# Adjacency rows swept up and down, with each loaded block used in two products

### What is the reference?

```python
h = relu(layernorm(x)); x = x + relu(adj @ (h @ W0) + b0)
h = relu(layernorm(x)); h = relu(adj @ (h @ W1) + b1)
                        x = x + relu(adj @ (h @ W2) + b2)
h = relu(layernorm(x)); t = adj @ h
                        x = x + h @ K0 + t @ K1 + (2 * (adj @ t) - h) @ K2 + b3
h = relu(layernorm(x)); x = x + ((adj @ h) / adj.sum(-1, keepdims=True)) @ W3
```

### What was edited?

The target rows and source columns are cut into eight segments of 512 nodes, and `adj` into 8 x 8 blocks of 512 x 512, each loaded as two halves. Odd products (sweeps) go through the segments in the opposite order. A block below the diagonal of a sweep's order is multiplied into its own sweep's row and then, while its split halves are still there, into the same row of the next sweep, into a second accumulator (`next_acc`) that is put by in `part` and added when that row's turn comes. The two halves of the last diagonal block serve the first of the next sweep too. Only the first row of the first sweep is multiplied unsplit. The state now lies with nodes on partitions; the weight is multiplied onto the aggregated sums `z` at the end of each row, and mean, centering, variance and scaling of the layernorm are done by VectorE and ScalarE. All loops are written out. `adj` and `x` come in a matching layout.

```diff
-SEG = 1024
+SEG = 512
+HALVES = 2
+TILE = SEG * SUBS // HALVES
-WHOLE = [15, 31]
-RAW_SLOTS = 6
-SPLIT_SLOTS = 5
+RAW_SLOTS = 5
+SPLIT_SLOTS = 8
+OWN_BANKS = 3
+NEXT_BANKS = 2
+OUT_BANKS = 3
+LAG = 5
+HELD = 3
+LOOK_AHEAD = 4
+SUMMED = {(0, 6): range(8), (0, 7): range(8), (1, 2): range(3), (1, 3): range(4), (1, 4): range(5),
+          (1, 5): range(6), (2, 4): range(4), (2, 5): range(5), (3, 6): range(7), (3, 7): range(8),
+          (4, 1): range(1), (4, 2): range(2), (4, 3): range(3)}
+NORM = [("mean", 4), ("center", 4), ("square", 5), ("deviation", 6), ("inverse_deviation", 6),
+        ("normed", 7), ("high", 8), ("low", 8)]
 STEPS = {
+    0: [("evacuate", 0), ("weight", 2), ("bias", 3), ("residual", 3)] + NORM,
+    1: [("evacuate", 0), ("weight", 2), ("bias", 3), ("high", 4), ("low", 4)],
+    2: [("evacuate", 0), ("weight", 2), ("bias", 3), ("residual", 3)] + NORM
+       + [("turn", 9), ("turned", 10), ("keep", 11), ("kept", 12)],
+    3: [("evacuate", 0), ("turn", 2), ("keep", 2), ("high", 3), ("low", 3), ("kept", 3)],
+    4: [("evacuate", 0), ("weight", 2), ("residual", 3)] + NORM,
+    5: [("evacuate", 0), ("weight", 2), ("divide", 3)],
 }
+def seg_at(s, i):
+    return i if s % 2 == 0 else SEGS - 1 - i
+
+def own_order(s):
+    if s == 0:
+        order = []
+        for i in range(SEGS):
+            late = [i - 1] if 0 < i < SEGS - 1 else []
+            order += [(i, k) for k in range(SEGS) if k not in late] + [(i, k) for k in late]
+        return order
+    return [(1, 1), (2, 2), (0, 0), (1, 0), (2, 0), (2, 1)] + [
+        (i, k) for i in range(3, SEGS - 1) for k in [i] + list(range(i))] + [
+        (SEGS - 1, k) for k in range(SEGS)]
+
+def block_order():
...
+    for s in range(SWEEPS):
+        left = own_order(s)
+        while left:
+            i, k = left.pop(0)
+            ending = s < SWEEPS - 1 and i == SEGS - 1 and len(left) <= HELD
+            while held and not ending and len(blocks) >= ended[held[0][0], held[0][2]] + LAG:
+                take()
+            while len(held) >= HELD + (1 if ending else 0):
+                take()
+            blocks.append((s, i, k, False))
+            if s < SWEEPS - 1 and k < i:
+                held.append((s, i, k))
...
+for s, i in OWN_ENDED:
+    for step, later in STEPS[s]:
+        place(OWN[s, i][1] + later, step, s, i)
...
+            def evacuate(s, i):
+                if not copied(s, i):
+                    dve.wait_ge(item_done, OWN[s, i][1] + 1)
+                    wait_z_free(dve, s, i)
+                    dve.wait_ge(part_ready, NEXT_BEGUN.index((s - 1, SEGS - 1 - i)) + 1)
+                    nc.vector.tensor_tensor(z_of(s, i), own_bank(s, i), columns(part, seg_at(s, i)),
+                                            ALU.add).then_inc(row_summed, 1)
...
+            def weight(s, i):
+                wait_evacuated(pe, s, i)
+                wait_out_bank("weight", s, i)
+                for c in range(SUBS):
+                    step = nc.tensor.matmul(by_sub(out_bank("weight", s, i))[:, c, :],
+                                            by_sub(z_of(s, i))[:, c, :], WEIGHT[s], start=True, stop=True)
+                step.then_inc(bank_filled, 1)
...
+            def item(at):
...
+                for t in range(TILE // SEG):
...
+                    if n in SPLIT_COUNT:
+                        g_h, g_l = (g[p % 2][:, at_k:at_k + P] for g in (g_high, g_low))
+                        nc.tensor.matmul(acc, g_h, a_high[:, SLOT[n], rows], start=first, stop=False)
+                        nc.tensor.matmul(acc, g_h, a_low[:, SLOT[n], rows], start=False, stop=False)
+                        step = nc.tensor.matmul(acc, g_l, a_high[:, SLOT[n], rows], start=False, stop=last)
                     else:
+                        step = nc.tensor.matmul(acc, part[:, at_k:at_k + P], raw_tile(n)[:, rows],
+                                                start=first, stop=last)
+                step.then_inc(item_done, 1)
```

More of the change, by code:

```diff
@@ L35 @@
 ALU = mybir.AluOpType
+AXIS = mybir.AxisListType
 N = 4096
 P = 128
-BANK = 512
-SEG = 1024
+SEG = 512
 SEGS = N // SEG
-TILES = N // P
-SUB = SEG // P
-PRODUCTS = 6
+SUBS = SEG // P
+HALVES = 2
+TILE = SEG * SUBS // HALVES
+SWEEPS = 6
 EPS = 1e-5
-WEIGHTS = 7
-BIASES = 4
-WHOLE = [15, 31]
-SPLIT = [j for j in range(TILES) if j not in WHOLE]
-RAW_SLOTS = 6
-SPLIT_SLOTS = 5
[L53 to L56, removed]
@@ L85 @@
[L85 to L94, removed]
@@ L96 @@
[L96 to L112, removed]
@@ new lines, with empties @@
+    4: [("evacuate", 0), ("weight", 2), ("residual", 3)] + NORM,
+    5: [("evacuate", 0), ("weight", 2), ("divide", 3)],
+}
+FILLS = ("weight", "turn", "keep", "degree")
+def empties(step, s):
+    return (step in ("turned", "kept", "divide", "keep_degree") or step == "bias"
+            or step == "residual" and s == 4 or step == "low" and s == 3)
+def seg_at(s, i):
[10 more added lines that the diff above has]
+        (SEGS - 1, k) for k in range(SEGS)]
@@ new lines, in block_order, with take @@
+def block_order():
+    blocks, held, ended = [], [], {}
+    def take():
+        s, i, k = held.pop(0)
+        blocks.append((s, i, k, True))
+    for s in range(SWEEPS):
[10 more added lines that the diff above has]
+                held.append((s, i, k))
+            if not any(other == i for other, _ in left):
+                ended[s, i] = len(blocks)
+    return blocks
@@ new lines @@
+ITEMS = [(s, i, k, ahead, h) for s, i, k, ahead in block_order() for h in range(HALVES)]
+WHOLE_ROW = (0, 0)
+LOADS, LOAD_OF, FIRST, FINAL = [], [], [], []
+for at, (s, i, k, ahead, h) in enumerate(ITEMS):
+    key = (s - 1, SEGS - 1, SEGS - 1, h) if s and i == k == 0 else (s, i, k, h)
+    if key not in LOADS:
+        LOADS.append(key)
+        FIRST.append(at)
+        FINAL.append(at)
+    LOAD_OF.append(LOADS.index(key))
+    FINAL[LOAD_OF[-1]] = at
+SPLIT = [n for n, (s, i, k, h) in enumerate(LOADS) if (s, i) != WHOLE_ROW]
@@ new lines @@
+SPLIT_COUNT = {n: m + 1 for m, n in enumerate(SPLIT)}
+ADDED = [n for n, (s, i, k, h) in enumerate(LOADS) if k in SUMMED.get((s, i), ())]
+ADDED_COUNT = {n: m + 1 for m, n in enumerate(ADDED)}
+SUMS = {}
+for n in ADDED:
+    SUMS.setdefault(LOADS[n][:2], []).append(n)
+SUM_ORDER = list(SUMS)
+SLOT, BEFORE, SPLIT_AT = {}, {}, {}
+_held = [None] * SPLIT_SLOTS
+_at = 0
+for n in SPLIT:
+    slot = min(range(SPLIT_SLOTS), key=lambda c: -1 if _held[c] is None else FINAL[_held[c]])
+    SLOT[n], BEFORE[n] = slot, _held[slot]
+    _held[slot] = n
+    _at = max(_at, FIRST[n] - LOOK_AHEAD, 0 if BEFORE[n] is None else FINAL[BEFORE[n]] + 1)
+    assert _at <= FIRST[n]
+    SPLIT_AT.setdefault(_at, []).append(n)
@@ new lines, with place @@
+OWN, NEXT = {}, {}
+for at, (s, i, k, ahead, h) in enumerate(ITEMS):
+    group = (NEXT if ahead else OWN).setdefault((s, i), [at, at])
+    group[1] = at
+OWN_BEGUN, NEXT_BEGUN = list(OWN), list(NEXT)
+OWN_ENDED = sorted(OWN, key=lambda g: OWN[g][1])
+assert OWN_ENDED == [(s, i) for s in range(SWEEPS) for i in range(SEGS)]
+assert sorted(NEXT, key=lambda g: NEXT[g][1]) == NEXT_BEGUN
+assert all(OWN[g][1] < NEXT[g][1] for g in NEXT)
+STEPS_AT = {}
+def place(at, *step):
+    STEPS_AT.setdefault(at, []).append(step)
@@ new lines @@
+for c in range(SEGS):
+    for step in ("mean", "center", "square", "deviation"):
+        place(2 * c - 8, step, START, c)
+    for step in ("inverse_deviation", "normed"):
+        place(2 * c - 5, step, START, c)
+    for step in ("high", "low"):
+        place(2 * c + 1, step, START, c)
+for s, i in OWN_ENDED:
+    for step, later in STEPS[s]:
+        place(OWN[s, i][1] + later, step, s, i)
+for s, i in NEXT_BEGUN:
+    place(NEXT[s, i][1], "put_by", s, i)
+for s, i in SUM_ORDER:
+    at = next(a for a, those in SPLIT_AT.items() if SUMS[s, i][-1] in those)
+    place(at, "fold", s, i)
+    place(at + 2, "degree", s, i)
+    place(at + 3, "keep_degree", s, i)
@@ new lines, with filled_by @@
+BEGIN, END = min(STEPS_AT), max(STEPS_AT) + 1
+IN_ORDER = [step for at in range(BEGIN, END) for step in STEPS_AT.get(at, ())]
+FILLED = [step for step in IN_ORDER if step[0] in FILLS]
+FILL_COUNT = {step: u + 1 for u, step in enumerate(FILLED)}
+def filled_by(step, s, i):
+    if step == "keep_degree":
+        return ("degree", s, i)
+    if step in ("turned",) or step == "low":
+        return ("turn", s, i)
+    if step == "kept":
+        return ("keep", s, i)
+    return ("weight", s, i)
+assert [filled_by(*step) for step in IN_ORDER if empties(*step[:2])] == FILLED
@@ L121, in build, with ended_count, copied, evacuated_count @@
+def ended_count(s, i):
+    return OWN_ENDED.index((s, i)) + 1
+def copied(s, i):
+    return s == 0 or i == SEGS - 1
+def evacuated_count(s, i):
+    return sum(copied(*g) == copied(s, i) for g in OWN_ENDED[:ended_count(s, i)])
+def norm_count(kind, i):
+    return SEGS * NORMED.index(kind) + i + 1
+def column_count(p, i):
+    return (p - (p > 4)) * SEGS + i + 1
```

(125 more changed lines are left out.)

602 lines of the change are left out of this document (252 added, 350 removed).

### What does the profiler show before the change?

The page is one execution under the profiler, slowest core; times in us unless marked ns, Lnnn a source line. Parts: engine busy times, 40 slices in busy tenths (PEclk is TensorE's granted clock), DMA queues, the critical chain, the costliest instruction groups (busy, mean ns, idle before and its releaser), DMA issues.

```text
span 1222.2 us, 17773 instructions
## 1 busy us (share of the span) xinstructions
PE 1207.1 (99%) x5376; PEld 954.0 (78%) x5376; DVE 1040.0 (85%) x930; ACT 888.2 (73%) x1030; POOL 3.0 (0%) x10
## 2 busy tenths in 40 slices
PE   7999999999999999999999999999999999999997
PEld 5778878787887887787878778778777787877875
DVE  3899998988988998888876878779887989898996
ACT  6877777777777767777867677767677677777774
POOL 0000000000000000000000000000000000000000
PEclk9999999999999999999999999999999999999999
DMA  7799998989999998798888899899988989899994
GB/s 273 268 334 349 359 333 315 339 320 343 344 340 347 343 338 311 259 315 289 295 303 292 316 340 344 315 351 319 323 303 305 311 281 345 296 334 327 353 330 158
DMA packets 106315, 386.92 MB, mean 317 GB/s; under 512 B 11936, under 2 KB 11936, under 8 KB 106272
## 3 DMA queue, kind: packets, MB, share of 16 engines
q1 hardware_dynamic: 104976, 382.25, 87.6%
q0 software_dynamic: 576, 2.10, 0.5%
q10 hardware_dynamic: 720, 2.03, 0.5%
HBM read 384.24 MB, written 2.10 MB: 316 GB/s over the span
## 4 chain that ended last, share of the span: by engine, by line
PE 96%; DVE 1%; DMA 1%; ACT 1%; issue 1%; POOL 0%; DVEq 0%; POOLq 0%; SPq 0%; ACTq 0%
PE acc L659 79%; PE acc L570 8%; PE centered L570 3%; PE g_psum L608 3%; PE centered L592 2%; PE centered L625 1%; PE g_psum L625 1%; DMA raw<-adj_tiles 1%; DVE a_low L541 1%; DMA x<-x_t 0%; ACT scratch L350 0%; PE g_psum L606 0%; DVE scratch L499 0%; DVE g_low L467 0%; ACT a_high L405 0%
## 5 line engine op out<-in xcount | busy, mean ns | idle before, releaser
L541 DVE TENSOR_TENSOR a_low<-raw,a_high 128x1024 fp32r<-128x1024 f32 x720 | 850.4, 1220 | 120.9 <-ACT a_high L405 108.6
L405 ACT ACTIVATE a_high<-raw 128x1024 fp32r<-128x1024 f32 x720 | 758.0, 1063 | 259.8 <-PE acc L659 154.9
L659 PE MATMUL acc<-a_high,g_high 128*128 128x512 f32 x1440 | 477.3, 413 | 1.4 <-DVE a_low L541 0.8
L659 PE MATMUL acc<-a_low,g_high 128*128 128x512 f32 x1440 | 445.1, 390 | 0.0
L659 PE MATMUL acc<-a_high,g_low 128*128 128x512 f32 x1440 | 443.9, 389 | 0.0
L659 PEld LDWEIGHTS acc<-a_high,g_high 128*128 128x128 f32 x1440 | 268.1, 188 | 85.8 <-issue 31.8
L659 PEld LDWEIGHTS acc<-a_high,g_low 128*128 128x128 f32 x1440 | 270.3, 188 | 58.1
L659 PEld LDWEIGHTS acc<-a_low,g_high 128*128 128x128 f32 x1440 | 270.2, 188 | 57.9
L530 DVE TENSOR_TENSOR h<-h,raw 128x1024 f32 (+1 forms) x104 | 126.6, 1217 | 0.0
L570 PE MATMUL acc<-kept,g_whole 128*128 (+1 forms) x192 | 90.1, 591 | 0.0
L570 PEld LDWEIGHTS acc<-kept,g_whole 128*128 128x128 f32 x192 | 36.1, 188 | 28.4 <-issue 25.0
(11 more groups left out here) (57 smaller groups left out, 244.1 us busy)
## 6 DMA issues: line engine op xcount, KB each, us to landing
raw<-adj_tiles SPq DMA_DIRECT2D x720, 512.0 KB, 5.2
kept<-adj_tiles SPq DMA_DIRECT2D x8, 512.0 KB, 6.6
out_t<-x POOLq DMA_DIRECT2D x4, 512.0 KB, 5.1
x<-x_t ACTq DMA_DIRECT2D x3, 512.0 KB, 11.0
x<-x_t SPq DMA_DIRECT2D x1, 512.0 KB, 5.5
w<-weights ACTq DMA_DIRECT2D x1, 448.0 KB, 6.9
b<-biases ACTq DMA_DIRECT2D x1, 2.0 KB, 8.0
```

The costliest lines, as they stand in the source:

```text
L405: nc.scalar.activation(a_high[:, k % SPLIT_SLOTS, :], raw_tile(j), ACT.Copy).then_inc(high_ready, 1)
L541: nc.vector.tensor_tensor(a_low[:, slot, :], raw_tile(j), a_high[:, slot, :].bitcast(F32), ALU.subtract).then_inc(low_ready, 1)
L659: step = nc.tensor.matmul(y[:, s:s + BANK], g, a[:, slot, s:s + BANK], start=j == 0 and part == 0, stop=False)
```

### How fast was the old version?

| | before |
|---|---|
| time, median of three runs | 1223.41 us (1222.81 to 1223.43) |
| span of the profiled execution | 1222.2 us |
| PE busy | 1207.1 us (99%), 5376 matmul records |
| DVE busy | 1040.0 us (85%) |
| ACT busy | 888.2 us (73%) |
| DMA | 386.92 MB, mean 317 GB/s |

### Faster or slower?

New time over old: 1.0106, so slower.

The changed kernel takes 1236.35 us (median of four runs, 1234.71 to 1238.39) beside 1223.42 us before in the same runs: a ratio of 1.0106, 95% interval 1.0091 to 1.012. It is about 1% slower.

The account below looks back on a forecast made before the run. The prediction took TensorE to bound the kernel and summed its work to 1120 us after the change; about 15 us for start and end and 30 us for new gaps made 1165 us, range 1137 to 1200.

Parts of the forecast that it names:

- The saving in products: On TensorE: the same bookkeeping gives about 1193 us before and 1120 us after, some 73 us less.
- 15 us for start and end: Added to TensorE's summed work: about 15 us for the unfilled start and end of the kernel.
- 30 us for new gaps: Added to TensorE's summed work: 30 us for new gaps, mostly at the turns of the sweeps.
- Where the gaps were put: At five sweep turns, some 5 us each, from the last row's serial epilogue and short rows; a few in the first sweep.
- The way it could end slower: VectorE's small steps and splits queue up in every row, over 2 us at each of 48 row ends: about 1235 us; slower 0.12.

### Why was the prediction wrong: a VectorE that comes late, and a clock that falls while TensorE waits?

**The main cause.** The change made TensorE's work smaller and its supply later. TensorE's work, at full clock, fell from 1207.1 to 1139.7 us. Its idle time rose from 15.1 to 78.5 us, nearly all of it waiting for VectorE, and running at half clock after the longer waits took 15.5 us in place of none. The two losses, 63.4 and 15.5 us, are more than the 67.4 us saved. That the lateness is in large part that of a VectorE laden with row sums is shown by leaving out its 115 passes for them: idle time fell to 46.9 us, and the changed kernel then took 1187.9 us, 3% under the kernel before and inside the range of the prediction. In the kernel before nearly the same cut (112 passes) changed nothing (1223.7 us). That the clock's share follows from the waits is shown by filling seven of them with 23 idle products: 13 us less, though VectorE came no earlier.

**The saving in products: right.** The prediction priced 1193 us of TensorE work before and 1120 us after, 73 us less; measured were 67.4 us. Its sum left out about 14 us before (1207.1 less 1193) and 19.7 us after (1139.7 less 1120) of what the trace shows as work; the saving is little touched by that, but the time forecast from the sum after is 19.7 us short.

**"I add back 15 us for start and end and 30 us for new gaps": the term that was mis-sized.** Start and end took 17.3 us, and the new gaps 61.2 us in place of 30. With 33.5 us more idle, 15.5 us of slow clock and 19.7 us more work, the 1165 us forecast become the 1233.7 us of the profiled span.

**No term for the clock: the step that was missing.** The granted clock had been 1.00 in nearly every stretch before, and the sum counts an idle microsecond as one microsecond. After a wait of 4.48 us for a degree product TensorE ran seven microseconds at 0.52 of its clock. Over the whole execution half clock took 15.5 us.

**Where the gaps were put: right in a small part.** The prediction placed them at the turn of each sweep: the last row's end must be ready for its first user in the next sweep, and short rows then end one after another on VectorE. The last row's end held nobody up: at the turns stand single waits for split tiles, of 1.2 us and less. The short rows did wait, 4.8 us in three places after the first turn and 2.2 us after the fourth. The larger waits were others: the split tiles (19.0 us in all), the transposed state for the kept term (10.8 us), the first product ahead (10.1 us) and the folded row sums (6.4 us). The first product ahead stands in the diff: after the first row of the third and of the fifth sweep come only three more blocks, six half blocks, until three are held and one must be taken, while that row's last step is placed eight half blocks after its end. Leaving out the row sums hardly changed that wait (9.5 us).

**The row sums were not in the sum at all.** They were taken as unchanged work on an engine with time to spare, and on average it has that: 71% busy. But all eight blocks of a row were summed in the last two rows of the first sweep. There a half block with a split and a sum takes VectorE 2.27 us (it begins splits at 281.15 and 283.42 us, with a sum between them); TensorE needs 1.36 us where it multiplies the half block once, and twice that only where the second product follows at once. Just ahead of the 4.48 us wait stand two blocks that are multiplied once, and in the last row four in a row whose second product is put off. Dense sums alone don't make a wait, though: the last two rows of the fourth sweep sum all the blocks that they load too, and TensorE waited for only 3.1 us there (760 to 920 us). Which difference between the two sweeps decides that was not tested.

**The way it could end slower: near in the number, by luck in part.** It had VectorE's small steps and splits queue up behind each other in every row, at over 2 us for each of 48 row ends, 1235 us in all; the time is 1236.35 us. A VectorE that is behind is right. But its sum has neither row sums nor clock, and the waits are not at every row's end: TensorE waited for an ended row in ten places, 13.4 us in all. The rest are a few waits of 3 to 6 us in fixed places, many of at most 1.3 us, the start, and a clock that makes the long ones dearer.

**What decides whether the sums cost: place and amount together.** Spreading the sums over more rows without anything else made the kernel slower (1252.2 us), since each of the seven groups more brings a degree product of its own, and TensorE waited at nine of the twenty for 22.2 us in all. Moving the degree products six half blocks later alone gave 1226.2 us; VectorE was still behind, and other products waited instead. Both together gave 1212.4 us, under the kernel before, with as much work on VectorE. Not tried, and so open, is what is left in that kernel: 15.7 us of waits for split tiles, 13.9 us at the start, 9.7 us for the kept term and 8.2 us for the first product ahead.

### What carries over to other kernels?

Price a change that takes work off the bounding engine by its supply as well: for each step that the bounding engine waits for, compare its place in that engine's program with when the supplying engine can be there in its densest stretch, not on average; an engine 71% busy was behind for tens of microseconds. Give the bounding engine's waiting steps their place late, after work that is already there, and spread the extra passes; either alone brought little or did harm here. And where the bounding engine is TensorE, count a wait of some microseconds with the half clock that can follow it: here it followed seven waits and made them 15.5 us dearer.

### What did the runs show of the hardware?

Seven waits of TensorE were followed by a granted clock of 0.50 for some microseconds of full work (after 4.48 us idle: 0.52 in 250 to 257 us, then 1.00); over the execution 15.5 us were lost so, and with idle products in those waits the mean clock rose from 0.984 to 0.997. Not every wait was followed by it: after the 9.0 us ahead of the first product, and the shorter waits behind it, the granted clock was 1.00 (0 to 45 us). Idle products into a bank that is overwritten later cost nothing where they fit into the wait: 23 of them took 19.7 us, and the idle time fell by 19.8 us.

ScalarE's squares with a sum along the row leave a second record each, 128 of 188 ns beside 128 of 300 ns, which a price by the activation alone leaves out:

```profile
L406 ACT ACTIVATE squares<-centered 128x128 f32<-128x128 f32 x128 | 38.1, 300 | 95.2 <-DVE centered L526 95.2
...
L406 ACT ACTIVATION_READ_ACCUMULATOR squares<-centered 128x1 f32 x128 | 24.1, 188 | 0.0
```
